# The first front of an audio tower: order of weight loads, and place of the weight copies and of the fold of the expert weights

## The diff under test

The DMAs of w64, extra and the product-key weights count on a semaphore of their own (`s_w64`), the lattice is issued ahead of the constants and the rows, and the setup products wait for `s_w64` only. They write PSUM banks 7 and 5. ScalarE copies l0_a behind the first norm's square root, and the other weights behind the copy of the first attention's queries. The fold has chunk 0 behind the setup products, chunk 1 behind the attention scores, chunk 2 behind the attention output, and chunks 3 to 7 behind the gate logits, with the exponential of the gate between the copies of chunks 4 and 5; it uses banks 6 and 4. The transposes of the norms in all fronts write bank 0, not bank 4. The wait for constants and rows stands before the first norm's transposes on TensorE, before the `out_b` addition on VectorE and before the copy of ident16 on ScalarE.

```diff
@@ -401,20 +404,22 @@
             last.then_inc(s_ln_y, 1)
             dve.wait_ge(s_ln_y, seen(s_ln_y))
 
-        def ln_scalar(act, seen, dst=None, units=0, parts=C, slot=None):
+        def ln_scalar(act, seen, dst=None, units=0, parts=C, slot=None, own=None):
             act.wait_ge(s_ln_var, seen(s_ln_var))
             nc.scalar.activation(std[:], mv[:, :, 1], ACT.Sqrt, bias=eps[:]).then_inc(s_ln_std, 1)
+            if own is not None:
+                own(act)
             back_scalar(act, seen, slot)
             keep_sums(act, seen, seen.due(units))
             if dst is not None:
                 act.wait_ge(s_ln_yT, seen(s_ln_yT))
-                nc.scalar.activation(dst, ps[4][0:parts, 0:T], ACT.Copy).then_inc(s_yT_ready, 1)
+                nc.scalar.activation(dst, ps[0][0:parts, 0:T], ACT.Copy).then_inc(s_yT_ready, 1)
 
         def ln_tensor(pe, seen, src, units=0, parts=C):
             sum_rows(pe, seen, seen.due(units))
             pe.wait_ge(s_ln_y, seen(s_ln_y))
             for t in range(2):
-                last = nc.tensor.transpose(ps[4][0:parts, tile(t)], src[:, t], K("ident")[:, 0:P])
+                last = nc.tensor.transpose(ps[0][0:parts, tile(t)], src[:, t], K("ident")[:, 0:P])
             last.then_inc(s_ln_yT, 1)
             pe.wait_ge(s_yT_ready, seen(s_yT_ready))
 
@@ -470,17 +475,21 @@
                                                h[:, t], ALU.mult, ALU.add).then_inc(s_dve, seen.one())
             dve.wait_ge(s_dve, seen.steps)
 
-        def att_scalar(act, seen, causal, slot):
+        def att_scalar(act, seen, causal, slot, fold=False):
             act.wait_ge(s_att_max, seen(s_att_max))
             exps(act, ps[1], 0, causal).then_inc(s_att_exp, 1)
+            if fold:
+                fold_scalar(act, seen, range(1, 2))
             act.wait_ge(s_att_pT, seen(s_att_pT))
             n = (3 if causal else 4) * P
             nc.scalar.activation(prT[:, 0, 0:n], ps[2][0:P, 0:n], ACT.Copy).then_inc(s_att_pTc, 1)
             back_scalar(act, seen, slot)
 
-        def att_tensor(pe, seen, q, k, val, causal, slots):
+        def att_tensor(pe, seen, q, k, val, causal, slots, fold=False):
             sims(pe, ps[1], q, k, causal).then_inc(s_att_sim, 1)
             back_tensor(pe, seen, slots[0])
+            if fold:
+                fold_tensor(pe, seen, range(1, 2))
             pe.wait_ge(s_att_exp, seen(s_att_exp))
             prs_T(pe, ps[2], 0, causal).then_inc(s_att_pT, 1)
             pe.wait_ge(s_att_pTc, seen(s_att_pTc))
@@ -505,19 +514,20 @@
                 if c >= 2:
                     pe.wait_ge(s_folded, seen(s_folded))
                 for e in range(8):
-                    last = nc.tensor.matmul(ps[5 + c % 2][0:64, 64 * e:64 * e + 64],
+                    last = nc.tensor.matmul(ps[(6, 4)[c % 2]][0:64, 64 * e:64 * e + 64],
                                             lattice_raw[:, 64 * (8 * c + e):64 * (8 * c + e) + 64], W("out_w"),
                                             start=True, stop=True)
                 last.then_inc(s_fold, 1)
             if 7 in chunks:
                 pe.wait_ge(s_folded, seen(s_folded, 2))
+                pe.wait_ge(s_others, 1)
 
         def fold_scalar(act, seen, chunks):
             for c in chunks:
                 act.wait_ge(s_fold, seen(s_fold))
                 for half in range(2):
                     own = slice(64 * half, 64 * half + 64)
-                    folded = ps[5 + c % 2][0:64].rearrange("p (e q m d) -> p m q d e", e=8, q=4, m=2)[:, half]
+                    folded = ps[(6, 4)[c % 2]][0:64].rearrange("p (e q m d) -> p m q d e", e=8, q=4, m=2)[:, half]
                     dst = latt[own].rearrange("p (q d e) -> p q d e", q=4, d=8)[:, :, :, 8 * c:8 * c + 8]
                     for q in range(4):
                         last = nc.scalar.activation(dst[:, q], folded[:, q], ACT.Copy)
@@ -562,8 +572,6 @@
             dve.wait_ge(s_x_used, b + 1)
 
 
-            if b == 0:
-                dve.wait_ge(s_weights, 6 * 16)
             ln_vector(dve, seen, h, y, slot=0)
             back_vector(dve, seen, 1)
             att_vector(dve, seen, h, False, 3)
@@ -613,6 +621,8 @@
                     dve.wait_ge(s_dve, seen.steps)
             nc.vector.tensor_tensor(t64[:, :, 0:C], kvn[:, :, 0:C], y[:], ALU.add).then_inc(s_dve, seen.one())
             dve.wait_ge(s_dve, seen.steps)
+            if b == 0:
+                dve.wait_ge(s_weights, 2 * 16)
             nc.vector.tensor_tensor(t64[:, :, 0:C], t64[:, :, 0:C], two(R("out_b")), ALU.add).then_inc(s_dve, seen.one())
             dve.wait_ge(s_dve, seen.steps)
             ln_vector(dve, seen, t64[:, :, 0:C], u64[:, :, 0:C], slot=5)
@@ -914,23 +924,22 @@
             ranks_scalar(act, seen)
             act.wait_ge(s_tok_shift, seen(s_tok_shift))
             nc.scalar.activation(e9[:], e9[:], ACT.Exp).then_inc(s_tok_exp, 1)
-            if b == 0:
-                setup_scalar(act)
             keep_sums(act, seen, seen.due(3))
-            ln_scalar(act, seen, yT, units=1, slot=0)
+            ln_scalar(act, seen, yT, units=1, slot=0, own=setup_scalar if b == 0 else None)
             act.wait_ge(s_att_gT, seen(s_att_gT))
             nc.scalar.activation(qT[:, 0], ps[0][0:64, 0:T], ACT.Copy).then_inc(s_att_qk, 1)
             back_scalar(act, seen, 1)
             if b == 0:
-                fold_scalar(act, seen, range(0, 2))
-            att_scalar(act, seen, False, 3)
+                others_scalar(act)
+                fold_scalar(act, seen, range(0, 1))
+            att_scalar(act, seen, False, 3, fold=b == 0)
+            ln_scalar(act, seen, yT2[:], units=1, parts=2 * C, own=(lambda e: fold_scalar(e, seen, range(2, 3))) if b == 0 else None)
             if b == 0:
-                fold_scalar(act, seen, range(2, 6))
-            ln_scalar(act, seen, yT2[:], units=1, parts=2 * C)
-            if b == 0:
-                fold_scalar(act, seen, range(6, 8))
+                fold_scalar(act, seen, range(3, 5))
             act.wait_ge(s_l0_shift, seen(s_l0_shift))
             nc.scalar.activation(sc[:], sc[:], ACT.Exp).then_inc(s_l0_e, 1)
+            if b == 0:
+                fold_scalar(act, seen, range(5, 8))
             keep_sums(act, seen, seen.due(1))
             ln_scalar(act, seen, units=1)
             ln_scalar(act, seen, yT, units=1)
@@ -1025,19 +1034,22 @@
             last.then_inc(s_tok_score, 1)
             if b == 0:
                 setup_tensor(pe)
+                fold_tensor(pe, seen, range(0, 1))
             sum_rows(pe, seen, seen.due(3))
 
             if seen.dense:
                 pe.wait_ge(s_ranks, b)
+            if b == 0:
+                pe.wait_ge(s_weights, 2 * 16)
             ln_tensor(pe, seen, y, units=1)
+            if b == 0:
+                pe.wait_ge(s_first, 1)
             nc.tensor.matmul(ps[0][0:64, 0:T], l0_a[:], yT, start=True, stop=True).then_inc(s_att_gT, 1)
             back_tensor(pe, seen, 1)
             pe.wait_ge(s_att_qk, seen(s_att_qk))
+            att_tensor(pe, seen, qT[:, 0], yT, lambda j: y[:, j], False, (2, None), fold=b == 0)
             if b == 0:
-                fold_tensor(pe, seen, range(0, 2))
-            att_tensor(pe, seen, qT[:, 0], yT, lambda j: y[:, j], False, (2, None))
-            if b == 0:
-                fold_tensor(pe, seen, range(2, 6))
+                fold_tensor(pe, seen, range(2, 3))
 
             ln_tensor(pe, seen, y2, units=1, parts=2 * C)
             for t in range(2):
@@ -1045,7 +1057,7 @@
             last.then_inc(s_l0_logit, 1)
             back_tensor(pe, seen, 4)
             if b == 0:
-                fold_tensor(pe, seen, range(6, 8))
+                fold_tensor(pe, seen, range(3, 8))
             for n in range(16):
                 t, c = divmod(n, 8)
                 if n >= 4:
@@ -1654,10 +1666,11 @@
         def setup_sync(sp):
             sp.dma_start(w128_sb[:], w128).then_inc(s_tok_weights, 16)
             front_sync(sp, None, 0)
-            for dst, src in ((w64_sb[0:C], w64), (w64_sb[C:C + 1, 0:E1 * C + P], extra), (pk_sb[:, 0], pk_q), (pk_sb[:, 1], pk_k), (const_sb[:], const),
-                             (rows_sb[:], rows.partition_broadcast(P))):
+            for dst, src in ((w64_sb[0:C], w64), (w64_sb[C:C + 1, 0:E1 * C + P], extra), (pk_sb[:, 0], pk_q), (pk_sb[:, 1], pk_k)):
+                sp.dma_start(dst, src).then_inc(s_w64, 16)
+            sp.dma_start(lattice_raw, lattice).then_inc(s_lattice, 16)
+            for dst, src in ((const_sb[:], const), (rows_sb[:], rows.partition_broadcast(P))):
                 sp.dma_start(dst, src).then_inc(s_weights, 16)
-            sp.dma_start(lattice_raw, lattice).then_inc(s_lattice, 16)
             sp.dma_start(half_sb[:], half).then_inc(s_half, 16)
             for n in range(RING):
                 blocks_sync(sp, n)
@@ -1676,28 +1689,30 @@
             dve.wait_ge(s_zeroed, 4)
 
         def setup_tensor(pe):
-            pe.wait_ge(s_weights, 6 * 16)
```

(30 more changed lines are left out.)

## The computation

```python
h = tok(x)                        # tanh scores of 9 neighbours, softmax, weighted sum
h = h + attn0(layernorm(h))       # q, k from Wq, Wk; the values are the input itself
y = layernorm(h)
top, idx = top_k(y @ gate_w.T, 6) # 64 experts
w = softmax(top)
lattice_out = sum_k w[k] * (y @ lattice_weights[idx[k]])
f = y + lattice_out @ out_w.T + out_b
h = h + layernorm(f) * ln_g + ln_b
h = h + attn1(layernorm(h)); h = h + ffn1(layernorm(h))
h = h + attn2(layernorm(h)); h = h + product_key_ffn(layernorm(h))
h = h + attn3(layernorm(h)); h = h + ffn3(layernorm(h))
```

## The kernel as it stood

| | |
|---|---|
| median of 3 runs | 3962.47 us (3959.79 to 3967.44) |
| the profiled execution | 3971.55 us, span 3969.7 us |
| TensorE (PE) busy | 2933.9 us, 74% |
| VectorE (DVE) busy | 2640.8 us, 67% |
| GpSimd (POOL) busy | 2796.7 us, 70% |
| ScalarE (ACT) busy | 1363.6 us, 34% |
| chain that ended last | PE 44%, DVE 38%, ACT 9%, POOL 4%, issue 4%, DMA 1% |

### Profiler output for the unedited kernel

One profiled execution on the slowest core, in us unless ns is written; L12 is line 12 of the kernel. 1 busy time (PEld: TensorE's weight loads), 2 busy tenths in 40 slices (PEclk: granted clock), 3 DMA queues, 4 the chain that ended last, 5 costly groups with the idle time before them and its releaser, 6 DMA issues.

```text
span 3969.7 us, 54188 instructions
## 1 busy us (share of the span) xinstructions
PE 2933.9 (74%) x16742; PEld 1744.8 (44%) x16742; DVE 2640.8 (67%) x12757; ACT 1363.6 (34%) x3555; POOL 2796.7 (70%) x2916
## 2 busy tenths in 40 slices
PE   5367678787878878787787878788787878877744
PEld 3134345354544535454453545445354544535433
DVE  4667757686776768677676867767686776768322
ACT  2122233332423434242433324243332423333422
POOL 0177677777777777777777777777777777777771
PEclk6557678696867869687786958678696867869765
DMA  3022222132222213222221322222132222213220
GB/s 83 10 59 80 69 70 85 54 95 60 86 69 69 85 53 94 60 86 69 69 86 53 95 60 86 69 69 85 54 95 60 86 68 69 78 53 95 81 58 10
DMA packets 123561, 279.33 MB, mean 70 GB/s; under 512 B 53676, under 2 KB 55724, under 8 KB 122886
## 3 DMA queue, kind: packets, MB, share of 16 engines
q0 software_dynamic: 93184, 191.03, 17.5%
q1 hardware_dynamic: 30086, 84.84, 6.7%
HBM read 274.68 MB, written 0.99 MB: 69 GB/s over the span
## 4 chain that ended last, share of the span: by engine, by line
PE 44%; DVE 38%; ACT 9%; POOL 4%; issue 4%; DMA 1%; SPq 0%; POOLq 0%; DVEq 0%
PE psum L1162 5%; POOL rowbuf L1135 4%; PE psum L1467 4%; DVE lw L604 3%; DVE kvn L610 3%; DVE qT L1202 3%; PE psum L1096 3%; DVE cr L846 2%; DVE lw L798 2%; DVE kT L1202 2%; DVE i L794 2%; PE psum L456 2%; PE psum L1054 2%; DVE bv L841 2%; PE psum L431 2%
## 5 line engine op out<-in xcount | busy, mean ns | idle before, releaser
L1135 POOL DMA_INDIRECT rowbuf<-table,idxT x2912 | 2796.5, 960 | 1088.6 <-issue 881.7
L1457 PE MATMUL psum<-ranks,half_sb 128*128 128x484 f16 x512 | 202.7, 396 | 260.9 <-DVE qT L1202 126.0
L1202 DVE SCALAR_TENSOR_TENSOR qT<-psum,actT 128x484 f32<-128x484 f32 x256 | 167.6, 655 | 213.1 <-ACT actT L994 212.9
L1467 PE MATMUL psum<-qT,ring 128*128 128x242 f32 x1024 | 283.5, 404 | 0.0
L1467 PE MATMUL psum<-kT,ring 128*128 128x242 f32 x1024 | 263.7, 381 | 0.0
L1054 PE MATMUL psum<-latt,yT 64*121 64x512 f32 x512 | 217.1, 883 | 46.3 <-DVE lw L604 45.1
L1457 PEld LDWEIGHTS psum<-ranks,half_sb 128*128 128x128 f16 x512 | 50.5, 99 | 445.9 <-DVE qT L1202 254.6
L994 ACT ACTIVATE sm<-psum 128x484 f32<-128x484 f32 x256 | 147.5, 576 | 250.0 <-PE psum L1453 250.0
L1467 PEld LDWEIGHTS psum<-qT,ring 128*128 128x128 f32 x1024 | 222.4, 217 | 20.3 <-issue 2.3
L1452 PE MATMUL psum<-score_hi,half_sb 128*128 128x484 f16 x512 | 202.8, 396 | 32.3 <-ACT actT L994 30.0
L1162 PE MATMUL psum<-rowbuf,wmain 128*32 128x128 f32 x4608 | 211.9, 342 | 18.3 <-DMA rowbuf<-table,idxT 18.3
(11 more groups left out here) (365 smaller groups left out, 6354.0 us busy)
## 6 DMA issues: line engine op xcount, KB each, us to landing
ring<-blocks SPq DMA_DIRECT2D x128, 512.0 KB
rowbuf<-table,idxT POOLq DMA_INDIRECT x2912
xwin<-x SPq DMA_DIRECT2D x32, 272.2 KB
xT_sb<-xT SPq DMA_DIRECT2D x32, 62.5 KB
const_sb<-const SPq DMA_DIRECT2D x1, 1227.0 KB
half_sb<-half SPq DMA_DIRECT2D x1, 1182.0 KB, 25.7
rowbuf<-lattice SPq DMA_DIRECT2D x1, 1024.0 KB, 23.4
out<-h SPq DMA_DIRECT2D x16, 60.5 KB
```

What stands on the lines that cost most here:

```text
L1135: pool.indirect_dma_start(rowbuf[:, n % SLOTS, i], None, table, bass.IndirectOffsetOnAxis(ap=idxT[b % 2][:, at:at + 1], axis=0))\
L1202: nc.vector.scalar_tensor_tensor(masked[j % 2], ps[5][:, 0:DENSE * T], 64.0, expd[j % 2], ALU.is_gt, ALU.mult)\
L1457: nc.tensor.matmul(ps[5][:, 0:DENSE * T], half_of("sel", 128 * j), ranks[:], start=True, stop=True)\
L1467: last = nc.tensor.matmul(ps[6][:, h * T:h * T + T], ring[:, load % RING, n % LOAD, h], masked[j % 2][:, h * T:h * T + T], start=j == 0 an ...
```

## Forecast, written ahead of the run

Bound: the first front's chain of waits from a DMA through TensorE and ScalarE. Gains of 3.7, 3.5 less 0.8, and 8 us, less 3.4 and 0.7, gave about 10.3; 3962.5 - 10.5 = 3952.0 us, range 3946 to 3958.5.

## On the chip

About level: a run takes 0.24% less time than it did.

Over 22 runs of each kernel the median went from 3962.14 us to 3953.40 us, 8.7 us less; the ratio is 0.9976 with a 95% interval of 0.9966 to 0.9987, which is 5.2 to 13.5 us. The traced execution took 3957.14 us (span 3955.3, before 3969.7).

A forecast was written before the change was run, and what follows sets the result against it.

The forecast's parts named there:

- The setup products no longer wait for constants and rows: First front, TensorE: the setup products, started at 24.68 before, need only the small weights and run right behind the token scores.
- The first transposes would come at 30, held by the loads of constants and rows: First norm: transposes wait for constants and rows, landed at 29.5, and start at 30, 3.7 us earlier than 33.67.
- ScalarE's order: First front: one copy precedes the transposes; weight copies moved ahead of the attention scores and one fold copy cost about 0.8 us.
- The fold's new places: First front: two chunks off the path ahead of attention scores 3.5 us, second norm about 8 us; later chunks take back 3.4.
- The lead behind the first expert products: End of the first front: expert products start at about 57, not 67.93, and what follows is about 10.3 us early.
- Nearly all of it would reach the end: Behind the first front: the later chain hangs on it, so the shift reaches the end nearly whole, 3962.5 to 3952 us.
- The rival, the norm's PSUM bank: All 16 fronts: about 96 norm transposes in another bank, each 0.2 us longer, cost 19 us: 3971 us; slower 0.04.

## Review

### Why the prediction was right in its outcome

The time forecast was 3952.0 us, with 3946 to 3958.5 as the range; 3953.4 was measured, a gain of 8.7 us (5.2 to 13.5) where 10.5 was forecast. The main cause is that the chain of work up to the first expert product became 10.7 us shorter (45.27 to 34.55 us, counted from the exponential of the token scores), 6.1 us of it by the fold's new places, and that the whole kernel hangs on this stretch. When the second sequence starts, 8.1 us of it are left in both traces of the kernel after; TensorE's lower clock in a later stage of the first sequence took 2.2 to 3.4 us.

- **The setup products no longer wait for constants and rows.** Right: they started at 21.23 us, before at 24.68. With the old order of loads and the old wait put back alone, the first expert product came 2.5 us later. But at the start of the second sequence, counted in the same way, that kernel was only 0.4 us later, so what this part is worth to the whole is not shown.
- **The first transposes would come at 30, held by the loads of constants and rows.** This step failed. They came at 28.25, before at 33.67, released by VectorE's normalized tokens; 0.8 of these 5.4 us is the earlier arrival of the token inputs, which varies. The forecast kept the old landing time of the lattice for the whole set; in the new order the DMAs also finished sooner. The lattice landed 14.0 us behind its issue, formerly 23.4, and the table of half-precision constants, issued last of the weights, 21.4 us behind its issue instead of 25.7. Two kernels with the old order of loads, apart from the kernel before, showed 25.7 and 24.5 for that table, and four traces with the new order between 21.2 and 22.0.
- **ScalarE's order.** The forecast put no price of its own on the copies that no longer precede the first norm. Moving them behind the norm is worth 0.6 us by itself, for with the products early the copies fit ahead of the statistics. Before, 2.0 us of copies and a table load of 1.28 us stood between late products and the square root. The early table load is a part of the gain: it now runs at 22.07, in the time in which ScalarE waits for statistics. The Trainium skill has about 1283 ns for such a load (ScalarE: Activation LUTs, What ACT_TABLE_LOAD costs), and the trace agrees with 1.28 us; it adds a drain of 1.38 us, which isn't seen here, as in the kernel before the load began at 31.17 and the square root at 32.46; the measurement decides, and a switch cost 1.3 us.
- **The fold's new places.** Right in direction, and the largest part: with the fold put back alone, the first expert product came 6.1 us later (40.66 us behind the score exponential, after the change 34.55). Two chunks ahead of the attention scores cost 3.0 us; four chunks and a table load ahead of the second norm's square root cost 8.2 us; the shorter list behind the gate logits gave 5.0 back. The forecast had 2.7 and 8 us for the first two (3.5 less 0.8). The third was mis-sized: five chunks in place of two behind the logits were to take back 3.4 us, and between the two kernels they took back 5.0 (gate logits 59.15 to 42.59 us, 16.56 earlier; first expert product 67.93 to 56.38, 11.55 earlier). Three more chunks are 5.3 us of TensorE by themselves. The three parts put back one at a time sum to 2.5 + 6.1 + 0.6 = 9.2 of the 10.7 us. The other 1.5 us were not isolated; a likely reason, not tested, is that late products and copies ahead of the norm add up on the path only when both are there.
- **The lead behind the first expert products.** The forecast said 10.3 us; the trace gave 70.45 - 59.33 = 11.1 us at the first sum over the experts, 0.8 of it from the earlier arrival of the token inputs. That the sum is so close is in part luck: the transposes came 1.7 us earlier than forecast, and the fold behind the logits took back 1.6 us more.
- **Nearly all of it would reach the end.** Right as a mechanism. A delay of 52.4 us put into the work on the first sequence made the kernel about 53.5 us longer (uncertain by 8), and the second to the sixth sequence started 52.2 to 52.4 us later; no slack behind swallowed the shift. But the step left out that the lead shrinks within the work on the first sequence: the expert products of the second layer took 7.9 us before and 11.3 us after, all of them at a granted clock of 0.50 (1.2 GHz), and 10.1 us in a second trace of the same kernel. That took 2.2 to 3.4 us back: at the first gather the two traces of the kernel after were 7.7 and 9.6 us ahead of the one of the kernel before. The prediction had no term for the clock. How close the forecast of the end lay says little about this term, since the measured gain is known to 5.2 to 13.5 us only, and single traces drift apart by several us in the later sequences.
- **The rival, the norm's PSUM bank.** With the bank of the transposes changed alone in the kernel before, the ratio was 0.9997 (0.9981 to 1.0012), and the transposes kept their median of 408 ns against 409. From the setup products to the first expert product both took 43.25 us. The forecast's way to a slower kernel, 0.2 us more for each transpose or copy, didn't come about.

What stays open is why the clock rose early in that stage in some kernels and late or not at all in others. Three traces with the old order of loads took 7.2 to 8.0 us in it, among them the new kernel with only its loads and their wait put back (8.0); five with the new order took 10.1 to 11.3 us. The lead or delay with which the stage is reached doesn't order them. Eight traces don't exclude chance, and no run shows how the order of loads would reach this stage. The Trainium skill (TensorE: Matmul & The Clock Gate, Part 1: The HAM clock gate) says that activity releases the throttle, and that the number of products at the low clock varies from run to run. The variation agrees with 11.3 and 10.1 us in two traces of one kernel; a release by activity was not seen in the first of them, where TensorE was busy for 11.28 of 11.30 us and stayed at 0.50.

### What to carry to other kernels

When one engine's list holds side work with slack (a fold of weights, needed only later), look at what stands right behind it in that list: here a square root of 0.3 us stood behind four chunks of the fold and a table load and came 8.2 us late. But the work that is moved has to be done somewhere: three chunks more behind the gate logits took 5.0 us back. Give each group of loads the semaphore of its first user; a wait that counts all loads made the first setup product start at 24.68 us and not at 21.23. In a kernel whose turns follow from the first one, a shift in the prologue reaches the end once, as the delay of 52.4 us showed. Follow a small gain to a later point of the trace before booking it: of 10.7 us at the first expert product 8.1 were left when the second sequence started.

### What the runs showed of the hardware that was not expected

- The same bytes landed sooner in another order of issue: the last weight table landed 21.2 to 22.0 us behind its issue with the lattice ahead of constants and rows, and 24.5 to 25.7 us with it behind them. The cause was not looked into.
- A clear of 128x3456 elements on VectorE that waits for the instruction before it cost 3.73 us, 2.94 of work and 0.79 of idle ahead of it. The idle time stood there also when a reduction of 121x576 came before (ended 26.55, clear at 27.33), but not behind a clear: the statistics behind the last one followed it by 0.03 us (78.70 to 78.73).
- ScalarE runs a table load ahead of the semaphore wait of the activation that needs it: at 22.07 for a square root that began at 27.03.
